# DLRM tower on one core: fuller tiles for the outer product, and a first chunk that is turned on TensorE

**Profile.** The page is one execution under the profiler, slowest core; times in us unless marked ns, Lnnn a source line. Parts: engine busy times, 40 slices in busy tenths (PEclk is TensorE's granted clock), DMA queues, the critical chain, the costliest instruction groups (busy, mean ns, idle before and its releaser), DMA issues.

```text
span 2470.8 us, 45888 instructions
## 1 busy us (share of the span) xinstructions
PE 2380.4 (96%) x11792; PEld 2081.2 (84%) x11792; DVE 1883.9 (76%) x5373; ACT 548.5 (22%) x1316; POOL 1435.5 (58%) x1035
## 2 busy tenths in 40 slices
PE   0699999999999999999999999999999999999999
PEld 0588888888888888888888888888888888888885
DVE  5487777777778777777777877878778787787873
ACT  4222222222222222223213111111111111111111
POOL 6488866778678786766657434434344343443430
PEclk9999999999999999999999999999999999999999
DMA  6343333333343333444445322121221222212110
GB/s 172 85 90 79 80 76 84 77 79 80 86 102 82 77 82 85 99 106 95 99 96 154 84 46 51 39 51 44 45 51 39 50 46 44 51 39 50 46 31 0
DMA packets 427661, 177.63 MB, mean 72 GB/s; under 512 B 146482, under 2 KB 426992, under 8 KB 427609
## 3 DMA queue, kind: packets, MB, share of 16 engines
q1 hardware_dynamic: 422617, 175.82, 31.6%
q0 software_dynamic: 4992, 1.29, 0.6%
HBM read 153.89 MB, written 23.10 MB: 72 GB/s over the span
## 4 chain that ended last, share of the span: by engine, by line
PE 91%; POOL 4%; issue 2%; DMA 1%; DVE 1%; ACT 0%; SPq 0%; DVEq 0%; ACTq 0%; POOLq 0%
PE y_ps L1085 18%; PE y_ps L1086 17%; PE y_ps L1088 17%; PE y_ps L1087 17%; PE zo_ps L1069 10%; PE zo_ps L1070 5%; PE z_ps L1058 3%; POOL area L589 2%; PE z_ps L1059 2%; POOL po_lo L350 1%; POOL area L346 1%; DVE acc L955 0%; POOL w_lo L331 0%; PE xa_ps L1046 0%; PE y_ps L1184 0%
## 5 line engine op out<-in xcount | busy, mean ns | idle before, releaser
L955 DVE SCALAR_TENSOR_TENSOR acc<-y_ps,x,acc 128x200 f32<-128x200 f32 x4736 | 1652.5, 417 | 469.7 <-PE y_ps L1088 447.9
L1085 PE MATMUL y_ps<-w_hi,hT 128*128 128x500 f32 (+1 forms) x2048 | 799.6, 390 | 3.6 <-DVE acc L955 1.8
L1086 PE MATMUL y_ps<-w_hi,hT 128*128 128x500 f32 (+1 forms) x2048 | 787.0, 384 | 0.0
L1088 PE MATMUL y_ps<-w_st,hT 126*128 126x500 f32 (+1 forms) x2048 | 786.7, 384 | 0.0
L1087 PE MATMUL y_ps<-w_lo,hT 128*128 128x500 f32 (+1 forms) x2048 | 785.7, 384 | 0.0
L595 POOL TENSOR_TENSOR hT<-h_raw,hT 128x128 fp32r<-128x128 f32 x128 | 59.2, 462 | 780.8 <-ACT hT L784 780.8
L1085 PEld LDWEIGHTS y_ps<-w_hi,hT 128*128 128x128 f32 x2048 | 389.6, 190 | 66.9 <-DVE acc L955 4.0
L1087 PEld LDWEIGHTS y_ps<-w_lo,hT 128*128 128x128 f32 x2048 | 385.4, 188 | 70.6
L1088 PEld LDWEIGHTS y_ps<-w_st,hT 126*128 126x128 f32 x2048 | 386.0, 188 | 69.7
L1086 PEld LDWEIGHTS y_ps<-w_hi,hT 128*128 128x128 f32 x2048 | 390.5, 191 | 57.8
L1069 PE MATMUL zo_ps<-w_out,po_hi 117*128 117x400 f32 (+1 forms) x1280 | 387.5, 365 | 8.6 <-POOL po_lo L350 8.5
(11 more groups left out here) (92 smaller groups left out, 1279.2 us busy)
## 6 DMA issues: line engine op xcount, KB each, us to landing
area<-z_turned SPq DMA_DIRECT2D x384, 195.0 KB
area<-x_turned SPq DMA_DIRECT2D x64, 409.5 KB
z_turned<-z_turn SPq DMA_DIRECT2D x512, 28.0 KB, 1.6
h_raw<-z_turned SPq DMA_DIRECT2D x128, 64.0 KB
h_raw<-z_turned SPq DMA_DIRECT2D x384, 21.0 KB
area<-w_dram SPq DMA_DIRECT2D x38, 200.0 KB, 4.6
near_out<-x_turned SPq DMA_DIRECT2D x128, 58.5 KB
area<-w_dram SPq DMA_DIRECT2D x114, 65.6 KB
```

Source lines behind the costliest of these rows:

```text
L955: nc.vector.scalar_tensor_tensor(out=to, in0=part, scalar=scale, in1=to if f >= 2 else zo_sb[:, u, f * O:(f + 1) * O], op0=ALU.mult, op1=A ...
L1085: nc.tensor.matmul(y, hT[:, u, 0, :], w_hi[:, cols], start=True, stop=False)
L1086: nc.tensor.matmul(y, hT[:, u, 1, :], w_hi[:, cols], start=False, stop=False)
L1088: nc.tensor.matmul(y, hT[0:RS, u, 2, :], w_st[0:RS, cols], start=False, stop=True).then_inc(y_done, 1)
```

**Timings so far.**

- time, median of 3: 2472.37 us
- profiled execution, time / span: 2472.7 / 2470.8 us
- busy share: PE, PEld, DVE, ACT, POOL: 96%, 84%, 76%, 22%, 58%
- PE busy 0 to 60 us: 0.53 us
- PE busy 60 to 90 / 90 to 120 us: 17.07 / 22.49 us (granted clock 1.00 / 0.83)
- PE and POOL busy, 200 to 700 us: 500.00 and 374.98 us
- PE and POOL busy, 1400 to 1900 us: 500.00 and 215.50 us
- first matmul of layer 1: at 82.52 us
- DMA queue 1: 422617 packets, 175.82 MB, 31.6% of 16 engines' span

**Computes.**

```python
e = stack([tbl_f[ids[:, f]] for f in range(39)], axis=1)      # (512, 39, 16)
h = x0 = e
for W, b in ((W0, b0), (W1, b1), (W2, b2)):                   # W0 (200,39,39); W1, W2 (200,39,200)
    z = einsum('bfd,bgd,ofg->bod', x0, h, W) + b[None, :, None]
    h = relu(z)                                               # (512, 200, 16)
    xs.append(h)
z = sum(concatenate(xs, axis=1), axis=2)                      # (512, 600)
h = maximum(concatenate([z, dense_ctx], axis=1) @ W_top1 + b_top1, 0)   # 616 -> 512
h = maximum(h @ W_top2 + b_top2, 0)                                     # 512 -> 256
y = h @ W_top3                                                          # 256 -> 1
```

**Modification.** Of the last 30 inputs of the hidden state, 27 stay in nine tiles. The 39 pairs of each of the next two are laid over ten further rows of these nine tiles, and the bias takes the last row. The pairs of the last input stand three times in a tenth tile, which is contracted in one 200-column matmul of stacked hi and lo parts. The host packs these weights. For chunk 0, TensorE transposes the far operand of layer 0 and the hidden state into PSUM, where before both made the trip through DRAM. The first two chunks of layer 1 add their outer product at the end and not at the beginning, and the order of the work around them changes on all engines. TensorE gets extra transposes into an unused bank before and between these. The copies of the top network's first three transposed tiles stand ahead of the last ReLU.

```diff
 RS = 3 * GS
 GO = O - GA - GS
-NO = GO // SH
+NOF = GO // SH - 1
+NO = NOF + 1
+ER = -(-F // NOF)
+OR = PR + 2 * ER
...
-OT = 4
-NOG = -(-NO // OT)
+OUT_TILES = [slice(0, 4), slice(4, 8), slice(8, 9), slice(9, 10)]
+NOG = len(OUT_TILES)
+OUT_OF_HALF = [0, 0, 1, 1, 2, 3]
...
+LATE = 2
+HEAD = 4
+WARM = 24
...
+        x0_row4 = zo_sb[:, 0, 0:4 * F]
+        h0_rows = zo_sb[:, 1, 0:RS]
+        assert SH * (NT - 1) + 2 + PR <= 4 * F
+
...
+        def far0_ps(tiles):
+            bank = y_ps[0:PR, tiles.start // HEAD, 0:(tiles.stop - tiles.start) * P]
+            return bank.rearrange("p (t n) -> p t n", n=P)
+
+        HALVES0 = slice(0, HEAD), slice(HEAD, NT)
+        h0_ps = y_ps[:, 2, 0:P], y_ps[0:RS, 3, 0:P]
...
+            tiles = OUT_TILES[k]
+            if k == NOG - 1:
+                to = w_out[:, NOF, 0:O]
+                return engine.tensor_tensor(to, stage_out(layer, k)[:, 0, :], to.bitcast(f32), ALU.subtract)
+            return engine.tensor_tensor(w_out[:, tiles, O:2 * O], stage_out(layer, k), w_out[:, tiles, 0:O].bitcast(f32),
+                                        ALU.subtract)
+
+        def pair_products(engine, to, by, u, rows, tiles):
+            return engine.tensor_tensor(to[0:rows, u, :, :], to[0:rows, u, :, :],
+                                        by[0:rows, u, :].unsqueeze(1).to_broadcast([rows, tiles, P]), ALU.mult)
+
+        def pair_rests(engine, to, of, hi, u, rows):
+            return engine.tensor_tensor(to[0:rows, :, :], of[0:rows, u, :, :], hi[0:rows, :, :].bitcast(f32), ALU.subtract)
...
         def product_out(eng, engine, n, u):
-            eng.wait_ge(pairs_in[u], uses(n, u, 64))
-            pair_products(engine, pairs, near_out, u, NO).then_inc(pair_done, 1)
+            eng.wait_ge(pairs_in[u], uses(n, u, 112))
+            pair_products(engine, pairs, near_out, u, P, NO).then_inc(pair_done, 1)
 
         def rest_out(eng, engine, n, u):
-            eng.wait_ge(po_hi_done, n + 1)
-            pair_rests(engine, po_lo, pairs, po_hi, u).then_inc(po_lo_done, 1)
+            eng.wait_ge(po_hi_done, 2 * n + 2)
+            pair_rests(engine, po_lo, pairs, po_hi, u, P).then_inc(po_lo_done, 1)
...
 
             def read_h(n, c, u):
                 z = zt_dram[n, :, :]
-                sp.dma_start(h_raw[:, u, 0, :], z[0:GA, :]).then_inc(h_in[u], 16)
-                for j in range(3):
-                    sp.dma_start(h_raw[j * GS:(j + 1) * GS, u, 1, :], z[GA:GA + GS, :]).then_inc(h_in[u], 16)
+                if not isinstance(n, int) or n > 0:
+                    sp.dma_start(h_raw[:, u, 0, :], z[0:GA, :]).then_inc(h_in[u], 16)
+                    for j in range(3):
+                        sp.dma_start(h_raw[j * GS:(j + 1) * GS, u, 1, :], z[GA:GA + GS, :]).then_inc(h_in[u], 16)
+
                 sp.dma_start(near_out[0:PR, u, :], x0t_dram[c, 0:PR, :]).then_inc(pairs_in[u], 16)
+                row = z[O - 3, :]
+                twice = bass.AP(tensor=row.tensor, offset=row.offset, ap=[[P, 2], [0, ER], [1, P]])
+                sp.dma_start(near_out[PR:OR, u, :], twice).then_inc(pairs_in[u], 16)
                 for j in range(SH):
                     row = z[GA + GS + j, :]
-                    every = bass.AP(tensor=row.tensor, offset=row.offset, ap=[[0, F], [SH * P, NO], [1, P]])
-                    sp.dma_start(pairs[j * F:(j + 1) * F, u, :, :], every).then_inc(pairs_in[u], 16)
+                    every = bass.AP(tensor=row.tensor, offset=row.offset, ap=[[0, F], [SH * P, NOF], [1, P]])
+                    sp.dma_start(pairs[j * F:(j + 1) * F, u, 0:NOF, :], every).then_inc(pairs_in[u], 16)
+                row = x0t_dram[c, 0, :]
+                fields = bass.AP(tensor=row.tensor, offset=row.offset, ap=[[0, 2], [NOF * P, ER], [1, NOF * P]])
+                sp.dma_start(pairs[PR:OR, u, 0:NOF, :].rearrange("p t n -> p (t n)"), fields).then_inc(pairs_in[u], 16)
+                row = z[O - 1, :]
+                last = bass.AP(tensor=row.tensor, offset=row.offset, ap=[[0, PR], [1, P]])
+                sp.dma_start(pairs[0:PR, u, NOF, :], last).then_inc(pairs_in[u], 16)
...
             sp.wait_ge(w0_done, 1)
+            store_x0t(1, 1)
+            load_far(1, 1)
             store_x0t(0, 0)
-            store_x0t(1, 1)
-            load_far(0, 0)
-            load_far(1, 1)
             store_x0t(2, 0)
             load_far(2, 0)
             wait_split(sp, NG - 1)
+            sp.wait_ge(near_blank, 1)
+            sp.wait_ge(pairs_blank, 2)
             store_z0t(0, 0)
             load_h1(0, 0)
             store_x0t(3, 1)
             load_far(3, 1)
             store_z0t(1, 1)
             load_h1(1, 1)
+            store_x0t(4, 0)
+            load_far(4, 0)
             store_z0t(2, 0)
             load_h1(2, 0)
-            for c in range(NCH - 3):
+            store_z0t(3, 1)
+            load_h1(3, 1)
+            for c in range(1, NCH - 3):
...
                 gather(0, f)
             sum0(0)
+            rest0(pool, nc.gpsimd, 1)
+            product_out(pool, nc.gpsimd, 0, 0)
             product0(pool, nc.gpsimd, 2)
-            hidden_lo(0, 0)
+            rest_out(pool, nc.gpsimd, 0, 0)
+            sum0(1)
             rest0(pool, nc.gpsimd, 2)
-            sum0(1)
             product0(pool, nc.gpsimd, 3)
+            hidden_lo(1, 1)
+            product_out(pool, nc.gpsimd, 1, 1)
             sum0(2)
             rest0(pool, nc.gpsimd, 3)
+            rest_out(pool, nc.gpsimd, 1, 1)
+            product0(pool, nc.gpsimd, 4)
+            sum0(3)
+            rest0(pool, nc.gpsimd, 4)
             steps = 11
-            for c in range(NCH - 1):
+            for c in range(1, NCH - 1):
...
             def pairs_hi(n, u):
                 act.wait_ge(pair_done, n + 1)
-                if isinstance(n, int) and n == 0:
-                    act.wait_ge(p0_blank, 4)
                 wait(act, zo_mm, n)
-                nc.scalar.activation(po_hi[0:PR, :, :], pairs[0:PR, u, :, :], ACT.Copy).then_inc(po_hi_done, 1)
+                nc.scalar.activation(po_hi[:, 0:NOF, :], pairs[:, u, 0:NOF, :], ACT.Copy).then_inc(po_hi_done, 1)
+                nc.scalar.activation(po_hi[:, NOF, :], pairs[:, u, NOF, :], ACT.Copy, scale=is_lo_p[:]).then_inc(po_hi_done, 1)
...
+            def hidden_hi_first():
+                act.wait_ge(h0_turned, 2)
+                nc.scalar.activation(hT[:, 0, 0, :], h0_ps[0], ACT.Copy).then_inc(hT_hi, 1)
+                nc.scalar.activation(hT[0:RS, 0, 2, :], h0_ps[1], ACT.Copy, scale=is_lo_h[0:RS, :]).then_inc(hT_hi, 1)
+
+            act.wait_ge(gathered[0], 16 * F)
+            nc.scalar.activation(x0_row4.rearrange("p (k f) -> p k f", f=F),
...
-            product_hi(0, 0)
+            take_x0(0, 0, 0)
+            product_hi_first(0)
+            product_hi_first(1)
             take_near(2, 0)
             take_z0(0)
             relu0(0)
+            hidden_hi_first()
             take_chunk(3)
             product_hi(1, 1)
             take_near(3, 1)
-            take_x0(0, 0, 0)
             take_chunk(4)
-            hidden_hi(0, 0)
             take_z0(1)
...
             relu0(1)
+            pairs_hi(0, 0)
+            take_near(4, 0)
             product_hi(2, 0)
-            pairs_hi(0, 0)
+            take_x0(1, 1, 1)
+            hidden_hi(1, 1)
+            take_zo(0, 0)
             take_z0(2)
-            take_zo(0, 0)
             relu0(2)
             product_hi(3, 1)
...
-            act.wait_ge(top_in, 16 * 7)
-            for t in range(KT1):
+            def take_xT(t):
                 rows = min(P, TOP_IN - t * P)
                 act.wait_ge(xT_ps_done, t + 1)
                 nc.scalar.activation(xT[0:rows, t, :], top_xT_ps(t)[0:rows, :], ACT.Copy).then_inc(xT_done, 1)
+
+            relu12(2 * NCH - 2)
+            for t in range(3):
+                take_xT(t)
+            relu12(2 * NCH - 1)
+            act.wait_ge(top_in, 16 * 7)
+            for t in range(3, KT1):
+                take_xT(t)
...
                         if f >= 2:
                             dve.wait_ge(summed, F * n0 + done[second, f - 2])
+                        if late and f < 2:
+                            nc.vector.tensor_scalar(to, part, scale, None, ALU.mult).then_inc(summed, 1)
+                            continue
...
+                if isinstance(n, int) and n < LATE:
+                    dve.wait_ge(zo_copied, n + 1)
+                    for part in (0, 1):
+                        nc.vector.tensor_tensor(acc[:, u, part, :], acc[:, u, part, :], zo_sb[:, u, part * O:(part + 1) * O],
+                                                ALU.add).then_inc(zo_added, 1)
+                    dve.wait_ge(zo_added, 2 * n + 2)
                 nc.vector.tensor_tensor(z1_sum[:], acc[:, u, 0, :], acc[:, u, 1, :], ALU.add).then_inc(z_done, 1)
...
+                    if isinstance(c, int) and c < LATE:
+                        if (c, q) == (0, 3):
+                            z0_add(1)
```

(176 more changed lines are left out.)

87 lines of the change are left out of this document (48 added, 39 removed).

**Effect.** Faster: a run takes 1.1% less time than it did.

The changed kernel took 2445.41 us (median of 4 runs, 2443.51 to 2446.63) beside 2473.01 us (2471.56 to 2476.37) for the kernel before on the same chip: a ratio of 0.9886, 95% interval 0.9869 to 0.9903. That is 27.6 us less. The span of the profiled execution fell from 2470.8 to 2443.2 us.

A forecast was written before the change was run, and what follows sets the result against it. From about 120 us on TensorE was taken to bound the kernel, busy 96% of the span. Terms 24.7 + 10 + 4 = 39 us off 2472.4 gave 2433 us, 8 in 10 between 2420 and 2447.

The forecast's parts named there:

- a matmul less in each outer product: Outer products: one 400-column matmul goes from each of the 128, at 0.193 us, 24.7 us in all.
- the earlier start: Head: transposes replace DRAM trips of far operand and hidden state; part handed back through GpSimd and DRAM; 10 us net.
- the tail: End: transposed top inputs copied before the last ReLU, so TensorE no longer waits 3.4 us; 4 us with the issue.
- The predicted pitch of 0.193 us: Outer-product matmuls: their line holds 10% of the chain, 247 us over 1280 matmuls, 0.193 us each.
- the strongest case for a slower kernel: Layer 1: enlarged pair transfer makes GpSimd late, 0.8 us in each of 64 steps, 51 us, 2484 us; slower: 0.04.
- The first half of it: Head: layer 1, which starts at 82.5 us, could start near 72.
- waits for GpSimd would return part of the gain: First chunks: GpSimd's product and rest, about 3 us each, and queued layer 0 leave some of 9.5 and 8.5 us waits.

The follow-up runs named there:

- changed kernel, second trace: The changed kernel with no edit, timed again with more rounds and traced again: 2446.59 us, ratio 0.9890 to the kernel before.
- both edits: Changed kernel with VectorE's closing adds reading one SBUF input each and chunk 0's outer product three half units later: 2438.90 us, ratio 0.9852.

**Why the prediction was right, and which of its steps was not.**

The change made the kernel 27.6 us faster, 2445.4 us. The prediction had said 39 us and 2433, with a range to 2447, so the direction and the range held, the range by less than 2 us, and the sum was 12 us too large. Its three terms were 24.7 us for a matmul less in each outer product, 10 us for the earlier start, and 4 us for the tail.

**The main cause is the matmul that went.** TensorE bounds the kernel, and each of the 128 outer products lost one 400-column matmul. The steps of layer 2 went from 17.15 to 16.95 us. With one such matmul put back into each outer product, its output unused and all the rest of the change kept, the step was 17.14 us again and the kernel took 2468.0 us, 22.5 us more than the changed kernel's 2445.4, 21.4 more than the 2446.6 it took when timed again, and 20.3 to 21.0 more when each is held against the kernel before on its own chip. The predicted pitch of 0.193 us, from the share of the chain, was right (its last digit by luck, as that share is printed in whole per cent); 24.7 us was expected and 20 to 22.5 us measured. Between chunk 6 and chunk 126 the traces show 21.9 us where 120 x 0.193 = 23.2 would stand. Most of the missing 1.3 us is at the exchange of the weights between the layers, where the wait for the stacked weights is 2.8 us in this trace and was 1.6 before. Filling the rows from 117 to 128 cost TensorE nothing (a mean of 364 ns for a 400-column matmul, 365 before), and the longer transfers and the added ScalarE instruction did not make the steady steps late, which had been the strongest case for a slower kernel.

**The step that failed is the net gain of 10 us from the head.** The first half of it held: layer 1 begins at 71.8 us instead of 82.5, as forecast, though 14 matmuls of layer 0 that stood ahead of it before now stand inside it, about 2 us of work. But from there to the start of chunk 6 the changed kernel needs 9.95 us longer, although the seven outer products in this stretch have 7 x 0.193 = 1.35 us less work. So 11.3 us were handed back, and the head is worth -0.6 us, not 10. What was handed back can be counted in the traces, as TensorE's waiting time and the time that it is busy at the lower of its two clock levels (1.2 instead of 2.4 GHz), which costs half of itself:

| start of chunk 0 to start of chunk 6, us | length | TensorE waits | busy at the lower clock | length without both |
|---|---|---|---|---|
| kernel before | 135.9 | 8.2 | 10.9 | 122.2 |
| changed kernel | 145.8 | 16.4 | 13.8 | 122.5 |
| changed kernel, second trace | 147.1 | 16.7 | 16.0 | 122.4 |
| adds with one SBUF input | 142.7 | 10.7 | 19.9 | 122.0 |
| outer product of chunk 0 later | 138.6 | 11.5 | 8.8 | 122.7 |
| both edits | 139.8 | 9.0 | 16.9 | 122.4 |

(3.6 of the 10.9 us are the first of layer 1, where the profile's row gives a granted clock of 1.00 and the 500-column matmuls start 0.42 us apart, as at the lower level, and not 0.23.) The last column is the same within 0.7 us, as the layer-0 work that moved in and the seven matmuls that went nearly cancel. So waits and the clock explain the length: 8.2 us of waits more and 1.5 us for the clock make up 9.7 of the 9.95. The prediction had seen that waits for GpSimd would return part of the gain, and did not see two things:

- TensorE reaches the outer product of chunk 0 at 86.8 us and its rests are ready at 90.9. It waits 4.12 us, its granted clock falls to the lower level, and all but the last of the nine tile pairs then run at a pitch of 0.55 us instead of 0.29. Over 90 to 120 us the granted clock is 0.73, and 0.83 before the change. With this outer product three half units later (and the layer-0 step behind it one), the wait was 1.7 us, chunk 6 started 7.0 us earlier and the kernel took 2440.1 us (2434.2 to 2444.6), 5.3 us less than the changed kernel.
- The late adds of the outer product read two SBUF tensors on VectorE, and so does the add that closes the chunk. Beside GpSimd's tensor operations the three took 7.2 us, where 0.37 us is usual for one. TensorE stood for 8.2 us behind them and then worked at the lower clock for another 5.6 us. With the same three sums formed through PSUM, so that each add reads one SBUF tensor, they took 1.15 us beside the same GpSimd operations, TensorE's gap was 2.15 us, and the kernel took 2441.9 us (2441.7 to 2442.2), 3.5 us less than the changed kernel's 2445.4, and 4.7 less than the 2446.6 it took when timed again. It was not more because 3.0 of the 5.7 us of waiting that went came back as time at the lower clock (19.9 instead of 13.8 us).

The Trainium skill, "SBUF — State Buffer", section "Who interferes with whom", states that a VectorE instruction with two SBUF inputs contends with a GpSimd instruction that reads SBUF, and that one with at most one SBUF input, outside the 2-port modes, does not. This case's traces agree: 7.2 us against 1.15 us for three adds. The profile shows such an add as one long busy instruction and not as a wait, and the wait of TensorE is put down to ScalarE's copy for the transpose, two steps further on; this is why reading only waits and releasers points elsewhere.

With both edits the kernel took 2438.9 us (2436.8 to 2440.1), so the two stalls account for 6.5 of the 11.3 us by the medians (8.1 to 8.8 when each kernel is held against the kernel before on its own chip), and chunk 6 starts 5.8 us earlier. They overlap: with the outer product moved, the three adds already take 3.98 us instead of 7.2. In that trace TensorE waits hardly longer than before the change, 9.0 and 8.2 us, and what is left of the loss is mostly the clock (16.9 us at the lower level, 10.9 before, 3.0 us of time) and the 2 us of layer 0 that moved into the stretch. Waits of 0.4 to 3.4 us for GpSimd's rests stand before the outer products and layer-0 steps of the next chunks in these traces. No run takes them out, and why the clock fell behind one wait of about 2 us and not behind another stays open.

**The tail held roughly.** 4 us were predicted, and 1.9 to 3.0 us belong to the reordering; from the start of chunk 126 to the end the traces differ by 4.9 us, 0.2 of it the one matmul less of that step. With the old order put back alone, TensorE's wait of 3.4 us was there again and the kernel took 2448.5 us (2447.8 to 2449.8) beside 2446.6 (2445.2 to 2447.7), that is 1.9 us more. From chunk 126 to the end, the trace with the old order takes 65.1 us and both traces of the changed kernel 62.1, so 3.0 us of the 4.7 is the order. The kernel before took 67.1. Its clock stood at the lower level for 3.4 us of the top network (a granted clock of 0.72 over the 6 us from 2440 to 2446 us), which cost about 1.7 us and which the traces of the changed kernel and of the one with the old order do not have. As the one with the old order has the same wait of 3.4 us and not the fall, those 1.7 us are no part of the change as far as single traces show; that the tail came out near 4 us is in this part luck.

**What to carry to other kernels.**

A kernel bound by TensorE pays for each matmul by its columns and not by its rows (364 ns with 128 rows and 365 with 117), so filling the contraction to 128 rows to drop a tile is worth the pitch of that tile times its uses; read the pitch off the chain and not off the mean duration (0.193 against 0.365 us here). An earlier start is worth only as much as the first place where its work meets an operand from a slower path: put that step as late as the order allows. Count TensorE's waits and its time at the lower clock together: an edit that took 5.7 us of waits away here gave back 3.0 us of them by the clock. When VectorE closes something that others wait for, give its adds at most one SBUF input if GpSimd is busy beside it.

**What was not expected of the hardware.**

An add of two SBUF tensors on VectorE, 0.37 us by itself, took up to 3.0 us where it met one GpSimd operation, and three adds in a row met three operations in a row. It can be longer than one operation: in the second trace of the changed kernel one add of 128x200 lasted 6.44 us, across the end of a GpSimd operation of 2.98 us and five more of about 1 us each, and in the trace with both edits one at the same place lasted 6.47 us. The trace of the kernel before has the effect too, where a reader could have found it ahead of the change: VectorE's rest of a layer-0 product, of two SBUF tensors, takes 1.09 us for chunk 0, when GpSimd is idle, and 2.14 us for chunk 1, beside a GpSimd operation:

```profile
75.17 2.07 POOL L346 TENSOR_TENSOR area<-area 117x896 f32<-117x896 f32 x1
...
76.05 2.14 DVE L350 TENSOR_TENSOR p_lo<-area,p_hi 117x896 fp32r<-117x896 f32 x1 [1.08 <-ACT p_hi L760]
```

In the steady steps of layer 1 such long adds cost little that matters, as VectorE is busy for only 78% of the time from 200 to 700 us; there TensorE's step kept its length of 19.13 us (19.32 less the one matmul).

With transposes on TensorE in the idle time before the first chunk, layer 0 of chunk 0 ran at a pitch of 0.29 us a tile pair, where it was 0.55 us before the change (0.37 us for each 200-column matmul and 0.58 for each 400-column one in its timeline, although the granted clock of that stretch is given as 1.00). No run leaves the transposes out, so that they are the cause is likely and not shown. The gain did not last: after waits of 3.3 and 0.95 us for the hidden state the first 3.4 us of layer 1 ran at the lower clock, and so did most of the outer product of chunk 0 after the wait of 4.12 us.
